# Expert weights loaded and split during the fusion stage, and the routing of the next chunk issued in another order

### What does this kernel compute?

```python
h = x @ Wm + bm
t = h.reshape(bs * L_ * H, HD)                      # 8 heads of 32
w = softmax(t @ expert_emb)                          # 16 experts
topw, topi = top_k(w, 2)
hmid = gelu(einsum('td,edi->tei', t, W1) + b1)       # every expert, inner size 128
eo = einsum('tei,eio->teo', hmid, W2) + b2
comb = (take_along_axis(eo, topi) * topw).sum(axis=1)
x = x + comb.reshape(bs, L_, d) @ Wo + bo
```

### What was edited?

The experts' weights get their places in SBUF before the output projection, and `proj` and `cross` use those places for some of their own tiles. The fusion stage issues the loads of w1, w2, b2, sum_w and wo; ScalarE writes the high parts of w1 and wo after the square root and the high parts of its chunk step 1, GpSimd subtracts w1 after its fourth and wo after its sixth remainder. In the experts only a tile of 2 x 512 ones is set and a DMA copies it to the two rows of `stack`; the output bias is added block by block between GpSimd's first additions. In the order of the experts, `high` is an item of its own two places after `prod`, four chain steps follow each pair of `second` instead of two, `turn` stands four pairs earlier, the twelve DMAs that stack the heads are issued in three portions, and the next chunk's gates are stored before the load of half 24 of 32 instead of 28.

```diff
@@ -795,9 +795,11 @@
 
     x1, cn, cT, ch, cl = (keep[n] for n in ("x1", "cn", "cT", "ch", "cl"))
     with Phase(nc, "proj") as ph:
-        bias, ident, w = ph.sb("bias", [P, D]), keep["ident"], ph.sb("w", [P, KD, D])
-        wh, wl = ph.sb("wh", [P, KD, D], F32R), ph.sb("wl", [P, KD, D], F32R)
-        ah, al = ph.sb("ah", [P, 2, KD, CH], F32R), ph.sb("al", [P, 2, KD, CH], F32R)
+        bias, ident = ph.sb("bias", [P, D]), keep["ident"]
+        w = keep["w2"][:, :, :].rearrange("p e f -> p (e f)").rearrange("p (k d) -> p k d", k=KD)
+        wh, wl = keep["woh"], keep["wol"]
+        ah = keep["w1"][:, :, :].rearrange("p e i -> p (e i)").rearrange("p (s k c) -> p s k c", s=2, k=KD)
...
@@ -937,11 +939,14 @@
     with Phase(nc, "cross") as ph:
         qTh, qTl, qh, ql = (keep[n] for n in ("qTh", "qTl", "qh", "ql"))
         w, wh, wl = keep["wf"], keep["wfh"], keep["wfl"]
-        wc, junk = ph.sb("wc", [P, D]), ph.sb("junk", [P, D])
+        spare = keep["w2"][:, :, :].rearrange("p e f -> p (e f)")
+        wc, junk = ph.sb("wc", [P, D]), spare[:, 0:D]
         wcol, ident = keep["wcol"], keep["ident"]
-        cw, cwh, cwl = ph.sb("cw", [P, KD, P]), ph.sb("cwh", [P, KD, P], F32R), ph.sb("cwl", [P, KD, P], F32R)
+        cw = spare[:, D:2 * D].rearrange("p (k c) -> p k c", k=KD)
+        cwh, cwl = (keep["woh"][:, n, :].rearrange("p (k c) -> p k c", k=KD) for n in range(2))
         prob, total, rtotal = ph.sb("prob", [P, L]), ph.sb("total", [P, NB]), ph.sb("rtotal", [P, NB])
-        pTh, pTl = ph.sb("pTh", [P, LB, P], F32R), ph.sb("pTl", [P, LB, P], F32R)
+        pTh = keep["w1"][:, :, :].rearrange("p e i -> p (e i)")[:, 0:LB * P].rearrange("p (t c) -> p t c", c=P)
...
@@ -1136,6 +1144,11 @@
+            sp.dma_start(w1f[:, :], io["w1"]).then_inc(ffn_in, 16)
+            sp.dma_start(wof[:, :, :], io["wo"].rearrange("(k p) f -> p k f", p=P)).then_inc(ffn_in, 16)
+            for name in ("b2", "sum_w"):
+                sp.dma_start(keep[name][:, :], io[name]).then_inc(ffn_in, 16)
+            sp.dma_start(keep["w2"][:, :, :], io["w2"]).then_inc(ffn_in, 16)
...
@@ -1151,7 +1164,17 @@
                 if c >= 2:
                     pool.wait_ge(z_ready, (c - 1) * BPC)
                 pool.tensor_tensor(ml[:, c % 2, k, :], mul[:, k, :], mh[:, c % 2, k, :], ALU.subtract).then_inc(ml_done, 1)
+                if n == 3:
+                    pool.wait_ge(ml_done, n + 1)
+                    pool.wait_ge(ffn_split, 2)
+                    pool.tensor_tensor(w1[64:97, :, :].rearrange("p e i -> p (e i)"), w1f[64:97, :],
+                                       w1[64:97, :, :].rearrange("p e i -> p (e i)"), ALU.subtract).then_inc(ffn_split, 1)
+                    pool.wait_ge(ffn_split, 3)
+                if n == 5:
+                    pool.tensor_tensor(wol[:, :, :], wof[:, :, :], woh[:, :, :], ALU.subtract).then_inc(ffn_split, 1)
             pool.wait_ge(route_split, 4)
+            pool.wait_ge(ffn_split, 4)
+            pool.wait_ge(ffn_in, 80)
 
         @block.vector
         def _(dve):
@@ -1238,6 +1261,10 @@
                 ln.root(act, c)
                 if c >= 1:
                     high_n(c - 1)
+                if c == 1:
+                    act.wait_ge(ffn_in, 80)
+                    act.activation(w1[:, :, :].rearrange("p e i -> p (e i)"), w1f[:, :], ACT.Copy).then_inc(ffn_split, 1)
+                    act.activation(woh[:, :, :], wof[:, :, :], ACT.Copy).then_inc(ffn_split, 1)
             high_n(NC - 1)
 
         @block.tensor
@@ -1306,10 +1333,10 @@
 
     def route(c):
 
-        return {(0, 1): [("prod", c * KD)], (1, 1): [("prod", c * KD + 1)], (3, 1): [("gate", c)], (4, 1): [("expd", c)],
-                (CHAIN // 2 + 6, 1): [("turn", c)]}
-
-    order += [("prod", 0), ("prod", 1), ("gate", 0), ("expd", 0)]
+        return {(0, 1): [("prod", c * KD)], (0, 3): [("high", c * KD)], (1, 1): [("prod", c * KD + 1)], (1, 3): [("high", c * KD + 1)],
+                (3, 1): [("gate", c)], (4, 1): [("expd", c)], (9, 1): [("turn", c)]}
+
+    order += [("prod", 0), ("high", 0), ("prod", 1), ("high", 1), ("gate", 0), ("expd", 0)]
     order += [("chain", (0, s)) for s in range(CHAIN)]
     for j in range(blocks + lag):
         if j < blocks:
@@ -1323,9 +1350,9 @@
         if (j - lag) % 4 == 0:
             for n in range(2):
                 order.append(("second", given + n))
-                step = 2 * (t - 5) + n
-                if c + 1 < NC and 0 <= step < CHAIN:
-                    order.append(("chain", (c + 1, step)))
+                for step in (4 * (t - 5) + 2 * n, 4 * (t - 5) + 2 * n + 1):
+                    if c + 1 < NC and 0 <= step < CHAIN:
+                        order.append(("chain", (c + 1, step)))
             if given + 2 >= 8 * (combined + 1) + 4:
                 extras.append(("combine", combined))
                 combined += 1
@@ -1368,28 +1395,27 @@
...
+        ones = ph.sb("ones", [W1ROWS - 96, CH], F32R)
...
@@ -1412,11 +1438,12 @@
                 sp.dma_start(io["out"][c * CH:(c + 1) * CH, :].rearrange("(b p) d -> p b d", p=P),
                              x2[:, c * BPC:(c + 1) * BPC, :]).then_inc(stored, 16)
 
-            def stack_heads(c):
+            def stack_heads(c, portions=(0, 1, 2)):
                 sp.wait_ge(ring_read, ring["prod", (c + 1) * KD - 1] + 1)
                 if c >= 2:
                     sp.wait_ge(a_ready, (c - 1) * BLPC)
-                for rows, src in enumerate((th, tl, th)):
+                for rows in portions:
+                    src = (th, tl, th)[rows]
                     for h in range(4):
                         sp.dma_start(stack[rows * FD:(rows + 1) * FD, (c % 2) * KD:(c % 2 + 1) * KD, h, :].bitcast(F32),
                                      src[h * FD:(h + 1) * FD, :, :].bitcast(F32)).then_inc(stacked[c % 2], 16)
@@ -1425,21 +1452,19 @@
                 sp.wait_ge(ring_read, ring["turn", c] + 1)
                 sp.dma_start(io["gates"][c], gsb[:, :]).then_inc(gates_out, 16)
 
-            sp.dma_start(w1f, io["w1"]).then_inc(ffn_in, 16)
-            for dst, name in ((b2, "b2"), (sum_w, "sum_w")):
-                sp.dma_start(dst[:, :], io[name]).then_inc(ffn_in, 16)
-            sp.dma_start(w2[:, :, :], io["w2"]).then_inc(ffn_in, 16)
-            sp.dma_start(bias[:, :], io["bo"].partition_broadcast(P)).then_inc(ffn_in, 16)
-            sp.dma_start(wof, io["wo"].rearrange("(k p) f -> p k f", p=P)).then_inc(ffn_in, 16)
+            sp.wait_ge(ones_set, 1)
+            sp.dma_start(stack[96:W1ROWS, :, :, :].rearrange("p r h t -> p (r h) t").bitcast(F32),
+                         ones[:, :].bitcast(F32).unsqueeze(1).broadcast_to([W1ROWS - 96, 8 * KD, CH])).then_inc(rows_set, 16)
+            sp.dma_start(bias[:, :], io["bo"].partition_broadcast(P)).then_inc(bias_in, 16)
             stack_heads(0)
             store_gates(0)
             for n in range(NHALF // WB):
                 i = n * WB
                 rq, r, q, g, h = place(i)
                 c = i // HPC
-                if i % HPC == 2 * WB and c + 1 < NC:
-                    stack_heads(c + 1)
-                if i % HPC == HPC - WB and c + 1 < NC:
+                if i % HPC in (3 * WB, 4 * WB, 5 * WB) and c + 1 < NC:
+                    stack_heads(c + 1, (i % HPC // WB - 3,))
+                if i % HPC == 6 * WB and c + 1 < NC:
                     store_gates(c + 1)
                 if i % HPC == 0:
                     sp.wait_ge(gates_out, 16 * (c + 1))
@@ -1459,18 +1484,12 @@
 
         @block.gpsimd
         def _(pool):
-            pool.memset(stack[96:W1ROWS, :, :, :].rearrange("p r h t -> p (r h t)").bitcast(F32), 1.0).then_inc(ones_set, 1)
-            flat = "p e i -> p (e i)"
-            pool.wait_ge(ones_set, 1)
-            pool.wait_ge(ffn_split, 2)
-            pool.tensor_tensor(w1[64:97, :, :].rearrange(flat), w1f[64:97, :], w1[64:97, :, :].rearrange(flat),
-                               ALU.subtract).then_inc(ffn_split, 1)
-            pool.wait_ge(ffn_split, 3)
-            pool.tensor_tensor(wol[:, :, :], wof, woh[:, :, :], ALU.subtract).then_inc(ffn_split, 1)
-            for b in range(NB):
-                pool.tensor_tensor(x2[:, b, :], x2[:, b, :], bias[:, :], ALU.add).then_inc(x_added, 1)
+            pool.memset(ones[:, :].bitcast(F32), 1.0).then_inc(ones_set, 1)
+            pool.wait_ge(bias_in, 16)
             for i in range(NHALF):
                 rq, r, q, g, h = place(i)
+                if 0 < i <= NB:
+                    pool.tensor_tensor(x2[:, i - 1, :], x2[:, i - 1, :], bias[:, :], ALU.add).then_inc(x_added, 1)
                 if g == 0:
                     continue
                 pool.wait_ge(ring_read, ring["second", i] + 1)
@@ -1505,8 +1524,7 @@
                 c = j // BLPC
                 if j % BLPC == 0:
                     pe.wait_ge(stacked[c % 2], STACKED * (c // 2 + 1))
-                    pe.wait_ge(ffn_split, 4)
-                    pe.wait_ge(ones_set, 1)
```

(55 more changed lines are left out.)

### Where does the old version spend its time?

One profiled execution on the slowest core, in us unless ns is written; L12 is line 12 of the kernel. 1 busy time (PEld: TensorE's weight loads), 2 busy tenths in 40 slices (PEclk: granted clock), 3 DMA queues, 4 the chain that ended last, 5 costly groups with the idle time before them and its releaser, 6 DMA issues. The chain is left out here.

```text
span 1216.2 us, 18319 instructions
## 1 busy us (share of the span) xinstructions
PE 1079.4 (89%) x6617; PEld 622.9 (51%) x6617; DVE 776.8 (64%) x1754; ACT 680.5 (56%) x826; POOL 260.4 (21%) x297
## 2 busy tenths in 40 slices
PE   6889999999999999873899999894699899899997
PEld 4654443443443344362799998783343443443443
DVE  5669898888888888368556665476345355454443
ACT  4641376667766677734233333223478678578784
POOL 0001010011111111362400000215434234333443
PEclk9876699999999999986999999795799999899998
DMA  3000000000000000032100000004464564554642
GB/s 106 1 9 1 1 1 1 2 2 2 2 1 2 1 3 2 2 137 63 39 0 0 0 0 0 12 1 101 95 139 91 127 144 93 139 132 101 138 105 69
DMA packets 24618, 56.70 MB, mean 47 GB/s; under 512 B 4990, under 2 KB 15870, under 8 KB 20350
## 3 DMA queue, kind: packets, MB, share of 16 engines
q1 hardware_dynamic: 24544, 55.74, 18.7%
HBM read 46.02 MB, written 3.15 MB: 40 GB/s over the span
## 5 line engine op out<-in xcount | busy, mean ns | idle before, releaser
L713 ACT ACTIVATE att_prob<-att_banks 128x1024 f32<-128x1024 f32 (+3 forms) x320 | 270.6, 897 | 164.2 <-PE att_banks L671 162.9
L1561 ACT ACTIVATE ffn_hid<-ffn_banks 128x1024 f32<-128x1024 f32 x256 | 243.3, 1028 | 76.8 <-PE ffn_banks L1514 76.7
L735 DVE TENSOR_REDUCE att_pmax<-att_banks 128x1 f32<-128x512 f32 x384 | 242.4, 684 | 26.7 <-PE att_banks L649 25.8
L649 PE MATMUL att_banks<-keep_kst,keep_qst 62*128 62x512 f32 (+3 forms) x640 | 219.3, 482 | 11.1 <-DVE att_pmax L739 3.7
L649 PEld LDWEIGHTS att_banks<-keep_kst,keep_qst 62*128 62x128 f32 x640 | 102.2, 198 | 178.9 <-DVE att_pmax L735 106.6
L1659 DVE SCALAR_TENSOR_TENSOR keep_v<-ffn_banks,keep_b,keep_attn 128x512 f32<-128x512 f32 x128 | 95.4, 750 | 149.5 <-PE ffn_banks L1522 117.6
L1514 PE MATMUL ffn_banks<-ffn_stack,keep_w 98*128 98x512 f32 x512 | 162.3, 435 | 26.4 <-ACT ffn_hid L1561 15.6
L1479 POOL TENSOR_TENSOR keep_v<-keep_v 128x512 f32<-128x512 f32 x96 | 129.3, 1347 | 213.1 <-DVE keep_v L1659 208.8
L1514 PEld LDWEIGHTS ffn_banks<-ffn_stack,keep_w 98*128 98x128 f32 x512 | 89.6, 197 | 126.5 <-ACT ffn_hid L1561 93.3
L671 PE MATMUL att_banks<-keep_qst,keep_kst 64*128 64x512 f32 (+3 forms) x640 | 147.4, 402 | 5.5 <-ACT att_prob L713 5.4
L685 PE MATMUL att_banks<-att_prob,keep_vh 128*32 128x512 f32 (+3 forms) x1280 | 151.8, 548 | 0.1
(11 more groups left out here) (226 smaller groups left out, 1532.9 us busy)
## 6 DMA issues: line engine op xcount, KB each, us to landing
keep_attn<-scratch_gates SPq DMA_DIRECT2D x128, 256.0 KB, 4.9
ffn_stack<-ffn_th SPq DMA_DIRECT2D x32, 128.0 KB, 2.3
keep_attn<-in_x SPq DMA_DIRECT2D x4, 512.0 KB, 7.5
keep_x<-in_x SPq DMA_DIRECT2D x4, 512.0 KB, 7.3
ffn_stack<-ffn_tl SPq DMA_DIRECT2D x16, 128.0 KB, 2.3
out<-keep_x SPq DMA_DIRECT2D x4, 512.0 KB, 6.1
keep_wf<-in_ctx SPq DMA_DIRECT2D x1, 1664.0 KB, 7.2
keep_wf<-in_ctxT SPq DMA_DIRECT2D x1, 1602.0 KB, 9.9
```

The source lines that it names most:

```text
L649: return pe.matmul(banks[:, bank, 0:width], qst[rows, at(query(g, h, qb * P), P)], kst[rows, at(key(g, h, c * CH), width)], start=True, st ...
L713: act.activation(prob[:, k % plan.SLOTS, heads, off:CH], banks[:, 2 * pair:2 * pair + 2, off:CH], ACT.Exp, scale=SCALE).then_inc(exp_done, 1)
L735: return dve.tensor_reduce(out, banks[:, bank, 0:width], AX.X, ALU.max)
L1561: act.activation(hid[:, first:first + len(own), :], banks[:, A + UB * (j % AS):A + UB * (j % AS) + len(own), :], ACT.Gelu).then_inc(gelu_d ...
```

### How fast was the old version?

| | |
|---|---|
| time, median of three runs | 1222.32 us (1217.91 to 1225.9) |
| the profiled execution: time, span | 1218.17 us, 1216.2 us |
| granted TensorE clock, mean | 0.924 of full speed |
| busy over the span: PE, PEld, DVE, ACT, POOL | 89%, 51%, 64%, 56%, 21% |
| 780 to 810 us (fusion): PE busy, granted clock | 30.00 of 30.00 us, 0.97 |
| 840 to 850 us (start of the experts): PE busy, granted clock | 1.37 of 10.00 us, 0.50 |
| 1000 to 1020 us (experts): PE, DVE, ACT, POOL busy of 20.00 us | 19.45, 12.01, 16.98, 9.93 |
| DVE L1659 waiting for the gates' DMA, after 870 us | 19.7 us in 4 waits |

### Faster or slower?

The edit saved 1.0% of the run time.

The changed kernel takes 1209.2 us (median of four runs, 1206.99 to 1210.55) against 1220.7 us for the kernel before in the same set; the ratio is 0.9899 with a 95% interval of 0.986 to 0.9938. So it is faster by 1.0%, or 11.5 us. The profiled execution took 1210.55 us, its span is 1208.2 us, 8.0 us less than before (1216.2 us).

A forecast was written before the change was run, and what follows sets the result against it. TensorE was taken as continuously busy in the fusion stage and nearly so in the experts, apart from the start and chunk turns. Terms: 13.4 - 21 + 3 = about -4.5, so 1218 us, range 1206 to 1232.

The forecast's parts named there:

- The stall in the fusion stage: Fusion chunk 2: TensorE stalls 11.7 us behind GpSimd's queued remainders, plus 1.7 us of lower clock: +13.4 us.
- The start of the experts: Experts' start: DVE's routing chain no longer beside GpSimd's operations; 4.52 us comparison and about 2 us in others: -6 us.
- The turns of the chunks: Three chunk turns in the experts: earlier gates remove 2.24 us TensorE idle and 0.8 us slow matmuls each: -9 us.
- The projections: Experts: copies of `high` moved behind further GELUs save about 1.2 us at each of five projections: -6 us.
- The selection steps: Experts: four selection steps a pair instead of two fill DVE nearly to the 4.36 us between pairs: +3 us.
- The way to slower: DVE limits the four-step pairs (+13 us) and low clock lasts through more of the fusion chunk (+4 us): 1235 us.

### Why the kernel became faster, and where the prediction was off

The forecast was 1218 us, range 1206 to 1232, no real change with a lean to faster. The measured 1209.2 us lies inside the range, 9 us below the forecast. A change within 1% was given 0.68 and a gain of over 1% only 0.18; the measured 1.0% (ratio 0.9899) lies on the border between the two. Two gains and one cost were taken too small, and these errors partly cancel in the sum, which is luck. The main cause of the gain is that in the experts stage TensorE no longer waits at the turn of a chunk: the next chunk's routing ends four pairs earlier, so its gates are in SBUF before they are needed. The traces before and after can be laid on each other by landmarks that both have, DVE's counted gate multiplications above all; by these the three turns became 4.0, 4.9 and 4.7 us shorter; with only the routing put back at its old times the kernel took 1215.3 us, the three turns took 12.6 us more, DVE waited 5.32 us for the gates at the turn to chunk 1, and TensorE 2.08 us behind it. The second cause is that ScalarE's copy of a projection no longer stands directly behind it: with only that undone the kernel took 1218.15 us. The third is the start of the experts, 5.9 us shorter, where GpSimd's long operations no longer run beside DVE's first routing chain. A new stall of 11.4 us in the fusion stage, 13.7 us with the low clock behind it, eats nearly half of the three together (29.0 us): with the weight splits put behind GpSimd's last remainder the kernel took 1191.5 us.

- **The stall in the fusion stage** was forecast at 11.7 us of idle TensorE and 1.7 for the low clock after it. It measured 11.42 us idle, 11.64 between landmarks and 2.06 after: this step was right, and by its mechanism. It came from reading three queues in order: ScalarE reaches the copies only after the square root of fusion chunk 1, GpSimd waits for them, and the remainders of chunk 2 queue behind GpSimd's 4.49 us subtraction. After the stall TensorE's matmuls of 256 columns began 0.21 us apart until 817 us and 0.12 apart later; the granted clock is 0.50 from 812 to 816 us, the level of 1.2 GHz, and 1.00, that of 2.4 GHz, from 818. With the weight splits behind the last remainder no idle time stands there, and the way from the first remainder to the first gate multiplication is 13.5 us shorter.
- **The start of the experts** was forecast at -6 and measured -5.90. The forecast put this down to DVE's routing chain running beside GpSimd's long operations: a comparison of 4.52 us, where the steps ahead of it took 0.69, and about 2 us more in others. In the trace before, the four other slow steps took 1.63, 1.08, 1.07 and 1.10 us beside GpSimd's other weight subtraction and its additions of the bias; with the comparison that is 6.0 us too much. The run that put one such subtraction back beside the chain showed the larger part: one step of 4.38 us that ended 0.55 us behind GpSimd's 4.50 us operation, and the first gate multiplication 3.7 us later. No run put the additions back alone. The Trainium skill, SBUF — State Buffer, in the section SBUF: two separate sides, says that a DVE operation with two SBUF inputs and a GpSimd operation that reads SBUF take a shared pair of ports exclusively, and that the one that comes second is fully blocked. The traces agree for the long operations: the 4.52 us and the 4.38 us step both have two SBUF inputs, and reductions with one input kept 0.69 us, in the kernel before also while GpSimd's additions of the bias ran (849 us). One step with two SBUF inputs among these additions took 0.71 us (853 us), so beside short operations not each one is delayed.
- **The turns of the chunks** were forecast at -9 and measured -13.6: this is the first step that failed, in size and not in mechanism. The forecast priced a turn by 2.24 us of idle TensorE and 0.8 us of low clock in the first group of 16 matmuls. In the trace before, the granted clock was 0.74 from 948 to 950 us, 0.50 from 950 to 952 and 0.90 from 952 to 954, so the groups behind the first were slow too, and DVE, whose gate multiplications TensorE waits for, had stood 5.48 us behind the DMA. With only the routing undone, the turns became 12.6 us longer, and the first group of 16 matmuls behind the wait took 3.62 us in place of 1.92.
- **The projections** were forecast at -6 and measured -9.5, the second term that was too small. The forecast counted 1.2 us at each of five projections, the idle time of TensorE in one place. The trace before has six such projections (two in each of the first three chunks), with a wait of 1.22 us at three of them and of 0.84 at a fourth, and none over 0.3 at the other two: 4.5 us in all. What was saved is twice that. The run with only this undone lost 9.0 us by the clock and 9.4 between the first and the last gate multiplication. ScalarE is busy 14 to 17 of every 20 us in this stage; its two waits of 2.9 us a chunk cost 2.7 us in chunk 1 and as much in chunk 2, and 4.1 us in chunk 0, where the first of them lasted 9.24 us. How the price beyond TensorE's idle time comes about was not isolated.
- **The selection steps** were forecast at +3. The stretches that hold them became 6.6 us longer; going back to two steps a pair gave 3.8 of this, three steps 2.6, where kernels with four steps differ by up to 2.5 us among themselves. For the steps themselves the forecast was near; the rest was not foreseen, the third step that failed, in size, and its cause stays open. It stands in chunk 1, where going back to two steps gave nothing (53.7 us against 53.2, and 50.5 in the kernel before). There TensorE waits for ScalarE, which is behind the exponential with its two table loads, and the granted clock is 0.50 from 988 to 990 us. First the timeline of PE of the changed kernel, then that of the kernel before, where the granted clock was 1.00 and the 16 matmuls took 1.92 us:

```profile
986.46 0.74 PE L1532 MATMUL ffn_banks<-ffn_stack,keep_w 98*128 98x512 f32 x2 [1.26 <-ACT ffn_hid L1579]
...
988.19 3.40 PE L1540 MATMUL ffn_banks<-ffn_hid,keep_w 128*32 128x512 f32 x16
```

```profile
984.98 0.73 PE L1514 MATMUL ffn_banks<-ffn_stack,keep_w 98*128 98x512 f32 x2 [0.47 <-ACT ffn_hid L1561]
...
986.57 1.92 PE L1522 MATMUL ffn_banks<-ffn_hid,keep_w 128*32 128x512 f32 x16
```

- **The way to slower** (DVE the limit in the dense pairs, and a low clock through the fusion chunk, 1235 us) did not come: the four steps a pair cost 3.8 us over three chunks against going back to two, not 13, and in the fusion stage the clock was back at 1.00 within 6 us of the stall's end.

Summed, the landmarks give 13.7 - 5.9 - 13.6 - 9.5 + 6.6 = -8.7 us where the forecast had about -4.5. The medians give -11.5, with an interval of -17 to -8, so the landmarks of one pair of traces are within it. No run says where the difference lies; the stages ahead of the fusion alone differ by several microseconds from one trace to the next.

### What carries over to other kernels?

Before moving work under another stage, write down for each engine what stands in front of the moved operation and what stands behind it: here two operations that nothing needed soon cost 13.5 us because they were put ahead of remainders that TensorE needed, and nothing once they stood behind them. A short wait can cost more than the idle time that TensorE shows right there, 4.0 to 4.9 us for a turn with 2.1 to 2.6 us of it, since the slow matmuls behind it are paid as well; lay two traces on each other by counted landmarks to see the whole price. And give GpSimd no long operation while DVE is in a chain of short two-operand steps that something waits for.

### What did the runs show of the hardware?

- A GpSimd operation over 33 partitions with 2048 values each (4.5 us) held up a DVE step over two SBUF operands until the operation had ended, and the step itself ended 0.55 us later, in both cases: 4.52 us and 4.38 us in place of 0.69. In the second case DVE's next step, also over two SBUF operands and beside a 1.17 us GpSimd operation, took 1.11 us, and the steps behind it 0.69.
- Identical instructions ran at different times in the stages before the change: the first GpSimd remainder of the fusion stage began at 772.8 and 773.1 us in two traces of the same kernel and at 768.4 to 775.3 us in kernels with the same instructions up to there. Single runs of the changed kernel lie from 1205.05 to 1212.6 us.
- After 11.4 us of idleness TensorE ran at a granted clock of 0.50 for the first 4 us of dense matmuls and at 1.00 from 6 us on, which cost 2.06 us by the landmarks.
- The same wait is not always followed by the low clock. TensorE waited 2.39 us for ScalarE in chunk 0 of the experts in the kernel before and in the changed one (at 896 and 903 us); the next 16 matmuls took 3.61 us in the one, with a granted clock of 0.50 from 898 to 900 us, and 1.92 in the other, with 1.00 from 902 to 908.
